# Attention on one core: ScalarE copies a chunk's sums out, VectorE divides the copies in four pieces

## What was changed

At the first step of a new chunk ScalarE, after its exponential, copies `O` into `os` and `D` into `rec`. The first values of the new chunk wait for these two copies. VectorE divides the copies in four pieces of 128 columns, one ahead of each of the three groups of tasks of the second step and one ahead of the first group of the third step. The projection, and the tasks of the router that come behind it, are placed one step later. After the last chunk ScalarE copies two banks of 256 columns, and VectorE divides them in two pieces.

```diff
--- before.py
+++ after.py
@@ -1378,12 +1378,12 @@
             n, g = slots[k * len(slots) // len(todo)]
             tasks[n][g].append(task)
         tasks[first[c + 1] - 1][1].append(("row", c + 1))
-        tasks[first[c + 1] + 1][2].append(("proj", c))
+        tasks[first[c + 1] + 2][2].append(("proj", c))
     opening = [("max", 0, h, s, 0) for h in range(AH) for s in range(QCH[0][1])] + [("row", 0)]
     for c in range(EARLY):
-        tasks[first[EARLY] + 3 + c][2].append(("turn", c))
-    tasks[first[EARLY] + 9][0].append(("logits", 0))
-    tasks[first[EARLY] + 17][0].append(("rank", 0))
+        tasks[first[EARLY] + 4 + c][2].append(("turn", c))
+    tasks[first[EARLY] + 10][0].append(("logits", 0))
+    tasks[first[EARLY] + 18][0].append(("rank", 0))
     closing = [("proj", len(QCH) - 1)]
     number = {}
     for task in opening + [x for groups in tasks for group in groups for x in group] + closing:
@@ -1420,8 +1420,8 @@
         mx, rest = tile("mx", [P, AH, 4]), tile("rest", [P, AH, 4])
         nm = tile("nm", [P, 2, 4, AH, HD], BF16)
         NR, two = tile("NR", [P, 2, BANK], BF16), T["two"]
-        s_in, s_zero, s_s, s_e, s_pv, s_os, s_rec, s_m, s_mr, s_dve, s_nm, s_sq = map(
-            sem, ("in", "zero", "s", "e", "pv", "os", "rec", "m", "mr", "dve", "nm", "sq"))
+        s_in, s_zero, s_s, s_e, s_pv, s_copy, s_os, s_rec, s_m, s_mr, s_dve, s_nm, s_sq = map(
+            sem, ("in", "zero", "s", "e", "pv", "copy", "os", "rec", "m", "mr", "dve", "nm", "sq"))
         block = ctx.enter_context(nc.Block())
 
         @block.sync
@@ -1495,7 +1495,7 @@
                 else:
                     c = what[1]
                     pe.wait_ge(s_in, 16)
-                    pe.wait_ge(s_os, c + 1)
+                    pe.wait_ge(s_os, QCH[c][0] + QCH[c][1])
                     for s in range(QCH[c][1]):
                         m = pe.matmul(bank[:, s * P:(s + 1) * P], os_[:, s * P:(s + 1) * P], wo[:],
                                       start=True, stop=True)
@@ -1526,7 +1526,7 @@
                 col, w = 0 if i is None else i * P, width[c]
                 pe.wait_ge(s_e, n + 1)
                 if c and n == first[c]:
-                    pe.wait_ge(s_os, c)
+                    pe.wait_ge(s_copy, 2 * c)
                 for h in range(AH):
                     r = slice(HD * h, HD * (h + 1))
                     g = HD * (h // REP)
@@ -1562,6 +1562,15 @@
 
         @block.scalar
         def _(a):
+            def copied(c):
+                w = width[c]
+                a.wait_ge(s_pv, first[c + 1])
+                if c:
+                    a.wait_ge(s_m, number["proj", c - 1] + 1)
+                    a.wait_ge(s_os, QCH[c][0])
+                a.copy(os_[:, 0:w], O[:, 0:w]).then_inc(s_copy, 1)
+                a.copy(rec[:, 0:w], D[:, 0:w]).then_inc(s_copy, 1)
+
             for n, (c, kb, i) in enumerate(steps):
                 col, w = 0 if i is None else i * P, width[c]
                 a.wait_ge(s_s, n + 1)
@@ -1569,14 +1578,17 @@
                     a.wait_ge(s_pv, n - 1)
                 a.activation(pt[:, n % 2, :, col:w], S[:, :, col:w], ACT.Exp,
                              scale=float(HD) ** -0.5).then_inc(s_e, 1)
+                if c and n == first[c]:
+                    copied(c - 1)
                 b0, nb = SHARES[0]
-                if n == first[EARLY] + 1:
+                if n == first[EARLY] + 2:
                     a.wait_ge(s_sq, EARLY)
                     a.activation(E["ms"][:, 0:nb], T["squares"][:, 0:nb], ACT.Sqrt, bias=T["eps"][:, 1:2],
                                  scale=1.0 / C).then_inc(E["s_rt"], 1)
-                if n == first[EARLY] + 10:
+                if n == first[EARLY] + 11:
                     a.wait_ge(E["s_ex"], 1)
                     a.activation(E["pr"][:, 0:nb, :], E["pr"][:, 0:nb, :], ACT.Exp).then_inc(E["s_exd"], 1)
+            copied(len(QCH) - 1)
 
         @block.vector
         def _(v):
@@ -1639,18 +1651,18 @@
                                                    ALU.mult, ALU.add, T["squares"][:, b0 + s:b0 + s + 1])
                     m.then_inc(s_sq, 1)
 
-            def divide(c):
-                w = width[c]
-                v.wait_ge(s_pv, first[c + 1])
-                v.reciprocal(rec[:, 0:w], D[:, 0:w]).then_inc(s_rec, 1)
-                v.wait_ge(s_rec, c + 1)
-                v.tensor_tensor(os_[:, 0:w], O[:, 0:w], rec[:, 0:w], ALU.mult).then_inc(s_os, 1)
+            def divide(b):
+                c, part = b // 4, slice(b % 4 * P, (b % 4 + 1) * P)
+                v.wait_ge(s_copy, 2 * c + 2)
+                v.reciprocal(rec[:, part], rec[:, part]).then_inc(s_rec, 1)
+                v.wait_ge(s_rec, b + 1)
+                v.tensor_tensor(os_[:, part], os_[:, part], rec[:, part], ALU.mult).then_inc(s_os, 1)
 
             for what in opening:
                 task(what)
             first_half, second = choose(v, step, E, 0), place(v, step, E, 0)
             for n, (c, kb, i) in enumerate(steps):
-                k = n - first[EARLY] - 2
+                k = n - first[EARLY] - 3
                 if k == 0:
                     nb = SHARES[0][1]
                     v.wait_ge(E["s_in"], 64)
@@ -1662,16 +1674,18 @@
                                     E["scale"][:, b0:b0 + nb].unsqueeze(2).to_broadcast([P, nb, C]),
                                     ALU.mult).then_inc(E["s_r"], 1)
                 for g in range(3):
-                    if g == 2 and c and n == first[c]:
-                        divide(c - 1)
+                    part = 3 * (n - first[c]) + g - 3
+                    if c and 0 <= part < 4:
+                        divide(4 * (c - 1) + part)
                     for what in tasks[n][g]:
                         task(what)
-                if n >= first[EARLY] + 17:
+                if n >= first[EARLY] + 18:
                     next(second, None)
                     next(second, None)
-                elif n >= first[EARLY] + 9:
+                elif n >= first[EARLY] + 10:
                     next(first_half, None)
-            divide(len(QCH) - 1)
+            for b in range(QCH[-1][0], NB):
+                divide(b)
             for what in closing:
                 task(what)
             v.wait_ge(s_sq, len(QCH))
```

## What the kernel has to compute

```python
scores = jnp.einsum('bhtd,bhsd->bhts', q, k) / jnp.sqrt(jnp.float32(HD))
scores = jnp.where(causal[None, None], scores, jnp.float32(-1e+30))
att = jax.nn.softmax(scores, axis=-1)
y = jnp.einsum('bhts,bhsd->bhtd', att, v).transpose(0, 2, 1, 3).reshape(Bx, Tx, Cx)
x = x + y @ wo.T
flat = _rmsnorm(x, ln2_w).reshape(-1, Cx)
```

## Where the time went without the edit

| | us |
|---|---|
| time, median of 3 runs | 1655.74 (1654.24 to 1657.64) |
| profiled execution, span | 1652.7 |
| TensorE busy (matmuls) | 1468.8 (89%) |
| VectorE busy | 1071.1 (65%) |
| ScalarE busy | 657.3 (40%) |
| attention stage in the trace, first product with V to the last projection added | 974.4 to 1451.4 |
| maxima of the attention on VectorE (line 1610) | 233.4, 392 instructions |
| exponentials of the attention on ScalarE (line 1570) | 168.5, 110 instructions |

### Profiler output for the unedited kernel

The page is one execution under the profiler, slowest core; times in us unless marked ns, Lnnn a source line. Parts: engine busy times, 40 slices in busy tenths (PEclk is TensorE's granted clock), DMA queues, the critical chain, the costliest instruction groups (busy, mean ns, idle before and its releaser), DMA issues. The chain is left out here.

```text
span 1652.7 us, 19650 instructions
## 1 busy us (share of the span) xinstructions
PE 1468.8 (89%) x7830; PEld 696.9 (42%) x7830; DVE 1071.1 (65%) x1487; ACT 657.3 (40%) x585; POOL 101.3 (6%) x109
## 2 busy tenths in 40 slices
PE   4898996789999999999894788899999999989992
PEld 4343346334444444444342422222222333467772
DVE  5555544688888888887377867767676655035653
ACT  3000000487677676775354212233334434533330
POOL 0000000000000000000000000000000003600256
PEclk9899997989999999999897769999999999989996
DMA  4575730332322322310102171000000001111233
GB/s 159 193 247 188 242 116 2 117 136 83 112 95 82 124 83 92 115 42 0 44 0 100 35 192 44 1 1 1 1 1 1 1 1 56 45 51 52 70 84 100
DMA packets 58572, 128.44 MB, mean 78 GB/s; under 512 B 6853, under 2 KB 43757, under 8 KB 54765
## 3 DMA queue, kind: packets, MB, share of 16 engines
q1 hardware_dynamic: 55149, 120.31, 22.0%
q0 software_dynamic: 3328, 6.82, 1.4%
HBM read 109.52 MB, written 13.76 MB: 75 GB/s over the span
## 5 line engine op out<-in xcount | busy, mean ns | idle before, releaser
L646 PE MATMUL m_G<-room,m_hw 128*128 128x512 f32 (+1 forms) x1092 | 442.5, 565 | 6.4 <-DVE room L588 6.4
L1610 DVE TENSOR_REDUCE t_pm<-t_M 128x1 f32<-128x512 f32 (+3 forms) x392 | 233.4, 631 | 127.1 <-PE t_M L1467 84.3
L646 PEld LDWEIGHTS m_G<-room,m_hw 128*128 128x128 f32 x1092 | 208.5, 191 | 242.4 <-issue 225.7
L1570 ACT ACTIVATE t_pt<-t_S 128x2048 f32<-128x2048 f32 (+1 forms) x110 | 168.5, 1532 | 319.4 <-PE t_S L1517 197.9
L313 PE MATMUL a_ps<-a_at,H 128*128 128x512 f32 (+1 forms) x364 | 164.8, 595 | 10.8 <-DVE a_mm L263 10.8
L1467 PE MATMUL t_M<-KA,QA 96*128 96x512 bf16 (+3 forms) x392 | 136.3, 389 | 28.3 <-DVE t_pm L1610 23.6
L588 DVE TENSOR_TENSOR room<-room 128x3328 f32<-128x3328 f32 x42 | 150.8, 3618 | 6.8 <-ACT room L616 4.2
L582 DVE TENSOR_SCALAR room<-NM,Ecol 128x3328 f32<-128x3328 f32 x52 | 101.5, 1952 | 65.9 <-PE m_G L646 64.1
L1467 PEld LDWEIGHTS t_M<-KA,QA 96*128 96x128 bf16 x392 | 35.1, 98 | 201.6 <-DVE t_pm L1610 165.5
L1511 PE MATMUL t_S<-Q,K 32*128 32x512 f32 (+3 forms) x880 | 108.8, 564 | 3.0 <-ACT t_pt L1570 0.2
L618 ACT ACTIVATE room<-room 128x3328 f32<-128x3328 f32 x26 | 77.4, 2977 | 80.6 <-DVE room L582 80.6
(11 more groups left out here) (289 smaller groups left out, 1743.0 us busy)
## 6 DMA issues: line engine op xcount, KB each, us to landing
a_at<-in_adjT SPq DMA_DIRECT2D x26, 896.0 KB, 4.8
room<-in_adjT SPq DMA_DIRECT2D x14, 1664.0 KB, 7.0
a_at<-in_adjT SPq DMA_DIRECT2D x26, 768.0 KB, 4.3
XR<-in_adjT SPq DMA_DIRECT2D x6, 1664.0 KB, 6.9
H<-in_adjT SPq DMA_DIRECT2D x6, 1664.0 KB, 7.1
e_xt<-xtable SPq DMA_DIRECT2D x15, 256.0 KB, 3.0
ytable<-e_y SPq DMA_DIRECT2D x15, 256.0 KB, 2.4
q_cs<-in_rope SPq DMA_DIRECT2D x1, 3328.0 KB, 10.8
```

Source lines behind the costliest of these rows:

```text
L646: m = pe.matmul(G[:, k, 0:w], hw[:, b % 2, h * C:(h + 1) * C], ys[n % NY][:, c0:c0 + w], start=(n == 0), stop=(n == HEADS * NB - 1), skip_ ...
L1570: a.activation(pt[:, n % 2, :, col:w], S[:, :, col:w], ACT.Exp, scale=float(HD) ** -0.5).then_inc(s_e, 1)
L1610: v.tensor_reduce(pm[:, kc, h, s:s + 1], bank[:, 0:w], AX, ALU.max).then_inc(s_mr, 1)
```

## Timing with the edit

New time over old: 0.9934, so faster.

| | before | after |
|---|---|---|
| time, median | 1655.16 us (6 runs, 1653.28 to 1658.84) | 1644.83 us (6 runs, 1641.58 to 1648.25) |
| ratio, with its 95% interval | | 0.9934 (0.9918 to 0.9949) |
| profiled execution, span | 1652.7 us | 1644.8 us |
| VectorE, reciprocals and products of the division | 21.9 + 4.6 us | 24.5 + 7.6 us |
| ScalarE, copies out of the two banks | | 3.9 + 3.9 us |

The kernel is faster by 10.3 us, 0.66%. The timeline of the kernel after shows the end of the second chunk (in short, the second end), the same place as the earlier trace rows; the columns are those of the earlier trace rows.

What follows compares the result with a forecast made beforehand. VectorE was taken to set the pace around chunk ends, its division block holding up TensorE. Gains of 6 + 2 + 3 less 1.3 us, about 10 us, gave a forecast of 1646 us, range 1638 to 1654.

Steps and rivals of the forecast that it cites:

- VectorE holds the pace at a chunk end: Around a chunk's end VectorE sets the pace; its block of 3.36 + 0.69 us leaves TensorE standing for 2.92 us.
- ScalarE's copies cost about 0.69 us each: At a new chunk's start, two 512-column copies run during TensorE's next scores; values wait half a microsecond at most.
- VectorE's work does not shrink: In the division at a chunk's end, four pieces of 1.2 us cost 4.8 us against 4.05 us.
- Half of the 2.92 us that TensorE stood still: At the four dense chunks, half of TensorE's standstill is won: 1.5 us each, 6 us in all.
- 2 us at the fifth end: In the chunk with few maxima, some 2 us is won.
- 3 us at the sixth and last end: At the last boundary, 3 us is won of the 3.5 us that the values wait for the product.
- 1.3 us more at the end of the attention: After the last chunk, two copies, hand-overs and two pieces replace one reciprocal of 1.76 us: 1.3 us longer together.
- The way to the other side: Diagonal steps have no VectorE gap; pieces delay maxima 0.75 to 1 us at six boundaries, end adds 1.3; slower 0.07.

## Review

### Why the prediction was right in its sum, and where its steps were off

The measured outcome is 10.3 us less, 1644.83 us; 1646 us with a range of 1638 to 1654 us had been forecast. The main cause is that the division no longer holds up TensorE, and both halves of the change are needed for it. With ScalarE's copies, the later projection and one undivided division the kernel took 1649.94 us, 5.0 us less than before. Cutting that division into pieces gave the other 5.1 us: TensorE's waits for row maxima in the attention fall from 23.8 to 18.9 us. The pieces without the copies made the kernel 8.0 us slower, since the new chunk's values then wait for the last piece, 14.9 us in all. The later projection alone changed nothing (ratio 1.0, 0.9986 to 1.0014). The copies make the division something that nobody waits for soon; only then can it be cut up and put between the maxima.

That the sum came so close is in part luck. It held shorter waits and a longer end of the attention, 9.7 us in all, and nothing for the clock. In the profiled pair TensorE's idle time in the attention is 5.1 us less; another 2.0 us are matmul time, at a mean granted clock of 0.97 instead of 0.96. The copies' half shows in the waits only in part: with one undivided division the values wait 0.5 us instead of 6.0 us, but the projection waits 4.9 us instead of 2.4 us, and in all TensorE is idle for 1.7 us less and busy for 3.1 us less.

Point by point:

- *VectorE holds the pace at a chunk end, and its block of 4.05 us leaves TensorE standing.* Right. With the copies and an undivided block TensorE still stood 2.97 us for a maximum at the end of the third chunk; with the pieces the longest such wait in the attention is 1.1 us.
- *ScalarE's copies cost about 0.69 us each and the values wait half a microsecond at most.* Right, the copies a little cheaper: 0.58 and 0.59 us, and one wait of 0.47 us. The Trainium skill's page "PSUM — Partial Sum Buffer" (section "PSUM bank collisions raise a hardware error") says that a bank must not be read by one engine while another writes it, so that such accesses are to be guarded bank by bank. No run here shows a collision; what the traces show is how long the next writer waited until the bank had been read: up to 3.5 us behind VectorE's division, and 0.47 us behind ScalarE's copy.
- *VectorE's work does not shrink, 4.8 us in pieces against 4.05 us.* Right: reciprocals and products take 32.1 us in all instead of 26.5 us over seven chunks, 0.8 us more a chunk. A piece is 0.94 + 0.29 us, and where nothing stands between two pieces the next one starts 1.19 us after the first.
- *Half of the 2.92 us that TensorE stood still is won at each of the four chunk ends with many maxima, 6 us in all.* Too much. Over the first four steps behind these ends TensorE's idle time falls from 18.4 us to 15.0 and 14.3 us in two executions, by 3.4 and 4.1 us. The length of these steps falls by 2.4 and 5.9 us, because the busy time of the same matmuls moves with the granted clock: at the fourth end 2.3 of the 3.2 us gained are busy time, at 1.00 instead of 0.86, and at the first the changed kernel was once 2.0 us longer than before and once 0.7 us shorter. VectorE had little idle time to give: it was busy for 12.46 of 12.60 us over the pieces at the first end, and for 8.96 of 9.10 us at the second.
- *2 us at the fifth end, with few maxima.* About right for the waits. The four steps are 3.5 us shorter in both executions, but only 1.4 us of that are idle time; 0.6 us are four transposes of the router, which the change moves one step on and so out of these steps, and the rest is matmul time at a granted clock of 1.00 instead of 0.92. With the later projection alone, with the same matmuls in these steps at the same clock of 1.00, they took 18.86 us; against that the changed kernel gains 1.9 us.
- *3 us at the sixth and last end.* This step failed: the changed kernel saves 0.7 us there in its first four steps. The wait for the division was expected to vanish with the wait of the values, but the projection, placed only one step later, waits for the last piece, 2.55 us, in steps that last 1.94 us. With the projection two steps later still, the first six steps took 13.64 us instead of 17.34 us; before the change they took 18.04 us.
- *1.3 us more at the end of the attention.* Close: 0.9 us (7.16 us instead of 6.23 us). The sum took off the reciprocal of 1.76 us that the two pieces replace, but not the product of 0.42 us behind it.
- *The way to the other side: VectorE has no gap, the pieces only push the maxima back, 1661 us* (its terms give 1661.5 to 1663 us). VectorE was nearly without a gap at the first and the second end, yet TensorE's idle time fell there by 1.0 and 0.8 us.

In the profiled pair, whose spans differ by 7.9 us, the six chunk ends and the end of the attention give 5.7 us together (6.6 - 0.9); 1.3 us more lie in the later steps of the sixth chunk and 0.9 us ahead of the second. So the total came out near the mark while its terms did not: the last end gave 2.3 us less than expected, the fifth 1.5 us more with the help of the clock and of the moved transposes, and the four in front of them differ from execution to execution.

What the prediction left out is the clock. In the kernel before, TensorE's standstill of 1045.1 to 1048.0 us, at the end of the second chunk, is followed by a fall of the granted clock to one half, 1.2 of 2.4 GHz; the stretches of its trace are (length, busy us of PE, PEld, DVE, ACT, POOL, granted clock):

```profile
1043.70:1048.00 4.30, 1.41 (x17) 0.64 (x16) 4.27 (x4) 1.45 (x1) 0.00 (x0) 1.00 0.00 0
...
1051.00:1053.00 2.00, 2.00 (x10) 0.34 (x9) 0.96 (x2) 0.00 (x0) 0.00 (x0) 0.50 0.00 0
```

At that level eight matmuls of the sums take 1.94 us, which at the full clock take 1.06 us. The Trainium skill's page "TensorE: Matmul & The Clock Gate" (section "What's actually happening") says that the low rate is the default and that activity lifts it; this stretch agrees, with 0.50 granted behind the standstill and 1.00 ahead of it. It is no fixed price of a standstill, though: with the copies and one undivided division TensorE stood 2.98 us at the same chunk end, and the granted clock stayed at 1.00 from 1044 to 1064 us.

How much of the 10.3 us goes with the clock stays open. The mean granted clock was 0.932 over 24 runs of the kernel before on one chip and 0.936 over the six of the changed kernel, and within the 24 runs the time falls by about 1 us for each 0.001. An estimate from these numbers gives the clock some 4 of the 10.3 us; whether the shorter waits raised it is not shown.

### What to carry to other kernels

Where a slow reader of a bank of sums holds up the bank's next writer, let an engine with time to spare copy the bank out first (here twice 0.6 us on ScalarE, hidden behind other matmuls), and only then cut the slow work on the copy into pieces; the pieces alone made it worse, by 8.0 us. After moving a wait, look for the next reader of the result: here the projection inherited a wait of 2.55 us at the one chunk end whose steps are short, and moving it two steps further shortened that end by 3.7 us. An engine that is busy for 8.96 of 9.10 us has little to give: cutting up its work there won 0.8 us of TensorE's idle time where 1.5 us had been expected. And where the clock moves between executions, compare idle and busy time apart before a difference of two traces is put down to a change.

### What the runs showed of the hardware

The granted clock also fell without a long wait of TensorE. In the changed kernel at the second chunk's end (stretch, length, busy us of PE, PEld, DVE, ACT, POOL, granted clock):

```profile
1046.20:1055.30 9.10, 6.97 (x49) 1.79 (x47) 8.96 (x16) 2.47 (x2) 0.00 (x0) 1.00 0.01 2
1055.70:1059.10 3.40, 3.40 (x17) 1.91 (x17) 1.06 (x2) 0.00 (x0) 0.00 (x0) 0.50 0.00 0
```

No wait ahead of it is longer than 0.61 us, yet the clock goes from 1.00 to 0.50. Where it falls differs between executions of the same program: in the first four steps behind the first chunk end two executions had TensorE idle for 5.0 and 5.1 us, but busy for 24.7 and 21.9 us, at a mean clock of 0.83 and 0.94.

The reciprocal costs the same from a bank as from a copy: 0.94 to 0.96 us for 128 columns, 3.36 and 3.34 us for 512. So nothing of the gain comes from faster reading.
